# Four score banks instead of six, a later correction matmul and shorter LayerNorm arithmetic in a windowed-attention layer on eight cores

### What is the reference?

```python
q, k, v = x @ Wq + bq, x @ Wk + bk, x @ Wv + bv      # 16 heads of 64
# a window's queries see its own keys (causal) and those of the window before
attn = softmax(where(mask, -max, q k^T * 64 ** -0.5))
x = layernorm(x + (attn v) @ Wo + bo)
base = einsum('bsd,od->bso', x, W) + b
correction = einsum('bsr,or->bso', einsum('bsd,dr->bsr', x, V_r), C)
x = layernorm(x + base + correction)                 # eps 1e-5, no gain
```

### Which lines change?

The eight score groups use banks ps0 to ps3 in turn, and no longer u0 and u1. The correction is issued behind attention times V instead of ahead of it. LayerNorm leaves out the instruction that made the mean, and works with the sum in its place.

```diff
@@ _ln
-            kb.emit("ve", lambda e: e.tensor_scalar(
-                out=cols[:, C_M:C_M + 1], in0=cols[:, C_SUM:C_SUM + 1],
-                scalar1=1.0 / D, scalar2=None, op0=ALU.mult), inc="ve")
...
             kb.emit("ve", lambda e: e.tensor_tensor(
-                out=cols[:, C_M2:C_M2 + 1], in0=cols[:, C_M:C_M + 1],
-                in1=cols[:, C_M:C_M + 1], op=ALU.mult), inc="ve")
+                out=cols[:, C_M2:C_M2 + 1], in0=cols[:, C_SUM:C_SUM + 1],
+                in1=cols[:, C_SUM:C_SUM + 1], op=ALU.mult), inc="ve")
             tok = kb.emit("ve", lambda e: e.scalar_tensor_tensor(
-                out=cols[:, C_VAR:C_VAR + 1], in0=cols[:, C_VAR:C_VAR + 1],
-                scalar=1.0 / D, in1=cols[:, C_M2:C_M2 + 1],
-                op0=ALU.mult, op1=ALU.subtract),
+                out=cols[:, C_VAR:C_VAR + 1], in0=cols[:, C_M2:C_M2 + 1],
+                scalar=-1.0 / D, in1=cols[:, C_VAR:C_VAR + 1],
+                op0=ALU.mult, op1=ALU.add),
                 waits=[sq_tok], inc="ve")
             tok = kb.emit("ac", lambda e: e.activation(
                 cols[:, C_LNV:C_LNV + 1], cols[:, C_VAR:C_VAR + 1], AF.Ln,
-                bias=eps_c[:], scale=1.0),
+                bias=eps_c[:], scale=1.0 / D),
...
             nmr_tok = kb.emit("ve", lambda e: e.tensor_scalar(
-                out=cols[:, C_NMR:C_NMR + 1], in0=cols[:, C_M:C_M + 1],
-                scalar1=cols[:, C_RSTD:C_RSTD + 1], scalar2=-1.0,
+                out=cols[:, C_NMR:C_NMR + 1], in0=cols[:, C_SUM:C_SUM + 1],
+                scalar1=cols[:, C_RSTD:C_RSTD + 1], scalar2=-1.0 / D,
                 op0=ALU.mult, op1=ALU.mult), waits=[rstd_tok], inc="ve")
@@ main loop
             for g in (range(8) if att and PHASE >= 2 else []):
-                sb_banks = [(ps[0], "s0"), (ps[1], "s1"), (ps[2], "s2"),
-                            (ps[3], "s3"), (u0, "u0"), (u1, "u1")]
-                bank, bname = sb_banks[g % 6]
-                bres = R[bname]
+                bank, bres = ps[g % 4], R[f"s{g % 4}"]
...
-            if gi - 2 >= 0 and PHASE >= 4:
-                post_CORR(gi - 2)
 
             if att and PHASE >= 3:
...
             if gi - 2 >= 0 and PHASE >= 4:
+                post_CORR(gi - 2)
                 post_C1(gi - 2)
```

### What did one profiled run look like?

The page is one execution under the profiler, slowest core; times in us unless marked ns, Lnnn a source line. Parts: engine busy times, 40 slices in busy tenths (PEclk is TensorE's granted clock), DMA queues, the critical chain, the costliest instruction groups (busy, mean ns, idle before and its releaser), DMA issues.

```text
span 2436.5 us, 37042 instructions; the slowest of 8 cores (2419.1 to 2436.5 us)
## 1 busy us (share of the span) xinstructions
PE 1684.9 (69%) x12733; PEld 882.5 (36%) x12924; DVE 795.5 (33%) x1902; ACT 855.1 (35%) x1381; POOL 421.7 (17%) x297
## 2 busy tenths in 40 slices
PE   0117696868768586867769686876769686776865
PEld 0103343434334343433334343433334343433432
DVE  1112333334233333423233433424233332423332
ACT  2201424243342424244342524344342424334253
POOL 0010112121111312112021212112021212211121
PEclk9978798978879797887879787888978888787977
DMA  6521111101011111101011110101011110101000
GB/s 189 158 50 42 25 44 34 54 29 60 14 32 44 44 44 33 55 16 50 31 36 44 35 54 29 60 14 44 39 36 44 35 54 27 61 10 35 9 27 26
DMA packets 111294, 107.60 MB, mean 44 GB/s; under 512 B 89602, under 2 KB 89602, under 8 KB 111108
## 3 DMA queue, kind: packets, MB, share of 16 engines
q1 hardware_dynamic: 101892, 71.66, 10.2%
q0 software_dynamic: 9216, 33.56, 3.5%
HBM read 54.81 MB, written 33.55 MB: 36 GB/s over the span
## 4 chain that ended last, share of the span: by engine, by line
PE 54%; ACT 19%; DVE 11%; issue 7%; DMA 5%; SPq 2%; ACTq 1%; DVEq 1%; POOL 0%; POOLq 0%
PE p L394 13%; ACT ep L736 11%; PE p L649 9%; PE ps L649 9%; PE p L488 6%; PE ps L671 5%; PE p L671 5%; ACT aofm L544 4%; DVE y L454 4%; PE ps L426 3%; DVE y L514 2%; ACT outb L581 2%; PE u L772 2%; DVE ao L832 2%; PE u L816 2%
## 5 line engine op out<-in xcount | busy, mean ns | idle before, releaser
L544 ACT ACTIVATE aofm<-y 128x1024 bf16<-128x1024 f32 x128 | 135.3, 1057 | 654.8 <-DVE y L454 533.4
L526 POOL DMA_DIRECT2D out<-outb x64 | 36.7, 573 | 1723.8 <-DVE x2fm L414 1669.8
L394 PE MATMUL p<-wo,aofm 128*128 128x512 bf16 x960 | 311.0, 495 | 20.9 <-issue 20.8
L488 PE MATMUL p<-wt,x2fm 128*128 128x512 bf16 x961 | 263.1, 435 | 5.3 <-issue 2.4
L736 ACT ACTIVATE ep<-ps 128x512 bf16<-128x512 f32 x372 | 222.1, 597 | 64.3 <-PE ps L715 8.4
L681 ACT CAST v_sb<-p 128x512 bf16<-128x512 f32 x64 | 37.5, 585 | 532.7 <-PE p L671 532.7
L432 DVE CAST xr<-ps 32x128 bf16<-32x128 f32 x64 | 17.8, 279 | 592.3 <-PE ps L426 592.3
L426 PE MATMUL ps<-x2fm,vr 128*32 128x128 bf16 x512 | 64.7, 306 | 206.0 <-ACT ep L736 195.1
L394 PEld LDWEIGHTS p<-wo,aofm 128*128 128x128 bf16 x1024 | 120.6, 123 | 196.6 <-issue 151.5
L715 PE MATMUL u<-qfm,kfm 64*128 64x128 bf16 x448 | 37.8, 287 | 182.6 <-DVE x2fm L414 182.6
L488 PEld LDWEIGHTS p<-wt,x2fm 128*128 128x128 bf16 x1024 | 107.4, 109 | 142.5 <-issue 64.5
(11 more groups left out here) (96 smaller groups left out, 2303.6 us busy)
## 6 DMA issues: line engine op xcount, KB each, us to landing
x_sb<-x SPq DMA_DIRECT2D x16, 2048.0 KB, 8.4
out<-outb POOLq DMA_DIRECT2D x64, 512.0 KB, 2.9
xfm<-xb SPq DMA_TRANSPOSE x512, 2.3
y<-Wq SPq DMA_DIRECT2D x8, 512.0 KB, 4.3
y<-Wk SPq DMA_DIRECT2D x8, 512.0 KB, 4.0
y<-Wv SPq DMA_DIRECT2D x8, 512.0 KB, 4.3
y<-Wo SPq DMA_DIRECT2D x8, 512.0 KB, 4.3
y<-Wf SPq DMA_DIRECT2D x8, 512.0 KB, 4.3
```

The source lines that it names most:

```text
L394: fns = [(lambda e, ci=ci, b=bank, h=half: e.matmul(b[:], aofm[:, ci, :], wo[:, ci, h * 512:(h + 1) * 512], start=(ci == 0), stop=(ci == N ...
L488: fns = [(lambda e, ci=ci, b=bank, h=half, pw=pw: e.matmul(b[:], x2fm[:, pw, ci, :], wt[:, ci, h * 512:(h + 1) * 512], start=False, stop=( ...
L544: tok = kb.emit("ac", lambda e: e.activation(aofm[:].rearrange("p c f -> p (c f)"), ybuf[:], AF.Square, accum_out=cols[:, C_VAR:C_VAR + 1] ...
```

### How fast was the old version?

| | before |
|---|---|
| time, median of 3 runs | 2435.41 us |
| time of the profiled execution | 2438.02 us |
| span of its slowest core | 2436.5 us |
| mean granted TensorE clock of that core | 0.840 |
| PE busy | 1684.9 us, 69% |
| ACT busy | 855.1 us, 35% |
| DVE busy | 795.5 us, 33% |
| POOL busy | 421.7 us, 17% |

### What did the forecast say?

An iteration without QKV was taken as one chain of latencies of about 24 us, with no engine full. 2435 less 93 (banks) and 28 (correction) gave 2314 us, set to 2325 for the clock; range 2270 to 2390.

### Faster or slower?

Change in run time: -5.5%.

The changed kernel takes 2305.67 us (median of 8 runs) against 2438.65 us for the kernel before (median of 10 runs beside it): the ratio is 0.9454, with a 95% interval of 0.944 to 0.9468. That is 133 us, or 5.5%, less. The forecast was 2325 us with a range of 2270 to 2390.

A forecast was written before the change was run, and what follows sets the result against it.

The forecast's parts named there:

- The banks: Low-rank product starts two exponentials earlier, so projection and sums come about 1.45 us earlier: 93 us over 64 windows.
- The moved correction: Attention times V fills TensorE's wait for p0 and p1; feed-forward starts some 1.0 us earlier, counted in 28 windows: 28 us.
- The clock: Projection starts at half clock; if the clock rises no sooner, an earlier start gives part back: 2325 instead of 2314 us.
- strongest case for a slower kernel: Spaced-out score groups keep half clock through projection and feed-forward in 48 windows: about 2555 us; slower by over 2%, 0.03.
- LayerNorm: The dropped instruction lies beside ScalarE's square, for which VectorE already waits 0.61 us: gains nothing.

### Why was the prediction right, and where its terms were off?

The main cause of the gain of 133 us is twofold. The low-rank product no longer waits for the seventh of eight exponentials, and TensorE's clock no longer falls ahead of the feed-forward: a product of the feed-forward takes 382 ns and not 435. Step by step, the four banks alone bring 73.5 us (2438.53 to 2365.0). Useless products put into TensorE's wait ahead of the correction, with the banks, bring 54 us more by the clock alone (to 2310.88). The whole change, with the correction moved in their place, is at 2305.67; this last 5 us is not clear of noise. The first cause, undone alone in the changed kernel by putting the low-rank product into a bank that the seventh exponential frees, gives back 55.6 us (2361.3 for 2305.67).

- **The banks: right in mechanism, too high in size.** The prediction said that the low-rank product starts two exponentials (1.49 us) earlier, that the projection and not the mask still ends last, and that this is worth 93 us. The product does start 1.48 us earlier (5.20 to 3.72 us after the first exponential). In one iteration after the change the mask ended at 1168.59 and the sums started only at 1171.30, behind the projection. The four banks alone gained 73.5 us, and on top of the moved correction 52 to 56 (2357.83 or 2361.3 to 2305.67). The missing part went to the clock. On top of the moved correction, the projection starts earlier but takes 4.91 us and not 4.35, at a mean granted clock of 0.63 and not 0.71. With the four banks and nothing else, the projection gets shorter (4.76 to 4.33 us), but the feed-forward gets longer (3.89 to 4.73 us).
- **The moved correction: this term was mis-sized, and this is the step that failed.** The prediction let attention times V run in TensorE's wait, so that the feed-forward starts 1.0 us earlier, and priced this in 28 windows, 28 us. The start does come 1.0 us earlier, but the move brought 81 us alone (2438.53 to 2357.83) and 59 on top of the banks (2365.0 to 2305.67). The term held only the earlier start, and this is worth 19 us at most, and some 5 in the full change, not clear of noise. The larger part is the clock: before, a product of the feed-forward took 435 ns on average, after it takes 382, and the feed-forward falls from 3.89 to 3.16 us. The wait of the second residual for the feed-forward, 63.5 us, was read as a wait that an earlier start shortens by 1 us at a time. It was a wait for the clock: 62.8 us of it lie in the 28 windows whose feed-forward ran in part or all at half clock and took 4.0 to 5.0 us, and next to nothing in the 36 where it took 3.1.
- **The two errors nearly cancelled.** 93 and 28 were forecast, less some 11 for the clock; 73.5 and 59 came (or 52 and 81, counted in the other order). That the forecast of 2325 us lies only 19 us above the measured 2305.67 is in part luck: one term was too high and the other too low.
- **The clock: named as a risk, in the right place and in the wrong one.** The prediction said that a projection that starts earlier gives part back if the clock rises no sooner. It does: 0.5 us of the 1.48 an iteration are lost this way. Its strongest case for a slower kernel, spaced-out score groups that hold projection and feed-forward at half clock, came half true with the four banks and nothing else: the feed-forward fell to 0.66 of the clock in one iteration, and took 0.84 us more on average. This fall was not the one at the score groups: the clock was back at 1.00 after them, and fell again behind the thin stretch right ahead of the feed-forward (one-column sums, two waits, 64-column products), where TensorE was busy for 2.75 of 4.56 us. When that stretch was filled to 4.07 us without changing its length, the feed-forward kept the full clock. The change reaches the same another way. It adds no work, but with attention times V in the wait the stretch from the sums to the feed-forward takes 3.41 us on average and not 4.76, for 2.6 and 2.8 us of work.
- **LayerNorm: right.** The instruction left out ran beside ScalarE's square. Alone, the change of the arithmetic took 2435.39 us against 2438.53, a ratio of 0.9986 with an interval up to 1.0.

The Trainium skill, on the page "TensorE: Matmul & The Clock Gate", section "What's actually happening", says that the throttled state is the default and that activity releases it. By that rule the useless products should pay, and the trace agrees: 2365.0 to 2310.88 us. The Trainium skill, on the same page in the section "HAM oscillation — how this bites in real kernels", describes a kernel whose clock falls in long waits for DMA between bursts of products. The case here is another: with the four banks and nothing else, the waits of the thin stretch were 1.38 and 0.43 us, in 62 windows none was longer than 1.74 us, and the clock fell all the same.

What stays open: which share the one-column sums, the two waits and the narrow products each have in the fall was not tried. The stretch does not decide alone either. The kernel before has the same one (2.7 us of work in some 4.6), and its feed-forward was slow behind it in 28 windows of 64 and not in 60; why the four banks made it slow nearly every time is not shown.

### What carries over to other kernels?

Where work on TensorE is thin, read the granted clock of the stretch behind it before pricing a reorder: work moved into a wait can be worth more by the clock it keeps up (54 us here) than by the time it starts earlier (some 5 us, not clear of noise). Two changes on one chain of latencies share the clock, so measure them alone and together; 73.5 and 81 us made 133 here. And a bank that is handed on in turn ties its next user to the last reader in the program's order: which bank a late product takes decides what it waits for, here by 55.6 us.

### What was not expected of the hardware?

- Adding 384 products of 128x512, 94.4 us of TensorE's busy time, made both kernels faster: by 54 and 65 us. The mean granted clock of the slowest core rose from 0.854 to 0.874 with the banks, and from 0.840 to 0.879 without.
- Starting the projection earlier did not bring its full clock earlier by as much: with an unchanged correction, four banks and extra products it took 4.96 us, and with the late start and extra products 4.43.
- The clock can fall without a long idle time: with the four banks alone it did behind stretches in which no wait of TensorE was over 1.74 us, and in nearly all none over 1.38.
